# First feed-forward: the place of the next block's output projection in TensorE's order

## The chip, the cores and the metric

One core of a Trainium2 chip runs the whole program in one launch. The metric is the device time of one execution in microseconds (us). The engines are TensorE (PE, whose weight loads are shown as PEld), VectorE (DVE), ScalarE (ACT), GpSimd (POOL) and SyncE (SP, which issues DMAs). Each runs its own instructions in order, and they meet at semaphores.

## The reference, cut to what matters

The program is two transformer layers over 2048 tokens of 256 values: cross attention, a first feed-forward, a second cross attention with a small network, and a quantised feed-forward. The change lies in the first feed-forward, with the output projection of the first attention ahead of it and the query projection of the second attention behind it:

```python
# x: 2048 x 256; o: 2048 x 1024, the first attention's heads
x = x + (o @ Wo + bo + lora(o))            # output projection
h = square(relu(layernorm(x) @ W_fc.T))    # expansion, 256 -> 1024
y = h @ W_proj.T                           # contraction, 1024 -> 256
mem = 0; spikes = 0
for _ in range(5):                         # leaky integrate and fire
    mem = 0.9 * mem + y - (mem > 1)
    spikes += (mem > 1)
x = x + spikes / 5
q = layernorm(x) @ Wq + bq                 # queries of the second attention
```

## The kernel before, in words

The function `first_ffn` (line 1213) works on four blocks of 512 tokens; all of it is unrolled. The instructions of each engine are written out by hand in the order in which the engine takes them; there is no planner.

TensorE has six kinds of steps. `project(b)` (line 1278) multiplies the attention's result with the output weights into banks 0 and 1: four token tiles, each with 8 multiplications of 256 columns (in float32 each counts as two in the trace) and one more for the low-rank part. `turn_x(which, b)` transposes the normalised block into banks 2 and 3; `which` is 0 for the feed-forward and 1 for the queries. `expand(b)` (line 1301) makes eight column blocks of 128 features, alternately in banks 4 and 5; a bank is free again once ACT's relu has read it (`relu_ready`), and from block 2 on the expansion also waits for `q_done`, since the queries use the same banks. `contract(b)` (line 1316) starts only when all eight squares of its block are there (`h_done`) and writes banks 6 and 7, one per half of the block. `query(b)` multiplies for the queries. The order is:

```python
for b in range(BLOCKS):
    turn_x(0, b)
    if b + 1 < BLOCKS:
        project(b + 1)
    expand(b)
    contract(b)
    if b >= 1:
        turn_x(1, b - 1)
        query(b - 1)
```

ScalarE copies the turned block to SBUF (`copy_xT`), takes eight relus per block (`relus`, line 1381), copies the two halves of the contraction's result (`copy_y`, line 1395), and starts the queries' rounding. Between the relus it takes the square roots for the normalisations (`root`, line 1371): each waits until DVE has written the variances of that block (`sq_in`), and gives the root back (`sq_out`). There are eight such roots in a fixed order, norm(0,0), norm(0,1), norm(1,0), norm(0,2), norm(1,1), norm(0,3), norm(1,2), norm(1,3). `root(b - 1)` in block b belongs to norm(1, b - 1) and stands behind the third relu in blocks 1 and 2 and behind the last in block 3. `root(b + 1)` belongs to norm(0, b + 1) and stands behind the third relu in block 0 and behind the seventh in blocks 1 and 2.

GpSimd squares each relu (line 1365); it has two relu buffers to read from. VectorE runs, for each block, `add_out(b + 1)` (adds the projection to x), `norm(0, b + 1)`, `spikes(b)` (two halves of 14 instructions; from block 1 on `queries(b - 1)` stands between the halves), and `norm(1, b)` (lines 1492 to 1498). `norm(1, b)` needs the x that `spikes(b)` has written. SyncE stores the queries once DVE has split them into three parts (line 1252).

Of the kernel before, what the change touches and what calls it, by code (L numbers as in the profile page):

```python
# [29 lines left out]
BLOCKS = TOK // BLK  # L30
# [1182 lines left out]
def first_ffn(nc, I, S, mem, sem, tail):  # L1213
# [5 lines left out]
    with ExitStack() as ctx:  # L1219
# [25 lines left out]
        @block.sync  # L1245
        def _(sp):
            tail.sp(sp)
            for v in range(BLOCKS * DCH):
                b, c = v // DCH, v % DCH
                sp.wait_ge(q_done, v + 1)  # L1250
                for part in range(3):
                    sp.dma_start(S.qc[part, 2 * c:2 * c + 2, :, b * BLK:(b + 1) * BLK].rearrange("g r n -> (g r) n"),
                                 qc[:, c, part, :]).then_inc(q_stored[c], 16)
            for c in range(DCH):
                sp.wait_ge(q_stored[c], 16 * 3 * BLOCKS)
# [10 lines left out]
        @block.tensor  # L1266
        def _(pe):
            def turn_weights():
                pe.wait_ge(w_in, 16 * 4)

                pe.wait_ge(x_added, 2)
                for g in range(WT_UNITS):
                    for k, src in enumerate(turn_of(g)[0]):
                        last = nc.tensor.transpose(ps[:, g, k * P:(k + 1) * P], src, mem.ident[:])
                    last.then_inc(w_turned, 1)
                pe.wait_ge(w_ready, WT_UNITS)

            def project(b):

                if b == BLOCKS - 1:  # L1280
                    pe.wait_ge(tail.done, tail.count)
                for k in range(2):
                    if b >= 1:
                        pe.wait_ge(x_added, 2 * (b - 1) + k + 1)
                    for t in range(b * TPB + 2 * k, b * TPB + 2 * k + 2):
                        out = ps[:, k, (t % 2) * D:(t % 2 + 1) * D]
                        cols = slice(t * P, (t + 1) * P)
                        for p in range(PAIRS):
                            nc.tensor.matmul(out, mem.attn0[:, p, cols], mem.wo[:, p, :], start=(p == 0), stop=False)  # L1289
                        last = nc.tensor.matmul(out, mem.ipaT[:, cols], mem.ipaU[:], start=False, stop=True)  # L1290
                    last.then_inc(out_ready, 1)

            def turn_x(which, b):

                pe.wait_ge(xn_ready[which], TPB * (b + 1))
                for i in range(DCH):
                    for t in range(TPB):
                        last = nc.tensor.transpose(ps[:, 2 + i, t * P:(t + 1) * P], xn[:, which, t, i * P:(i + 1) * P], mem.ident[:])
                    last.then_inc(x_turned[which], 1)

            def expand(b):
                pe.wait_ge(xnT_ready[0], DCH * (b + 1))
                if b >= 2:

                    pe.wait_ge(q_done, DCH * (b - 1))
                for f in range(NF):
                    v = b * NF + f
                    if v >= 2:

                        pe.wait_ge(relu_ready, v - 1)  # L1310
                    for i in range(DCH):
                        last = nc.tensor.matmul(ps[:, 4 + v % 2, :], fcT[:, i, f * P:(f + 1) * P], xnT[:, 0, i, :],  # L1312
                                                start=(i == 0), stop=(i == DCH - 1))
                    last.then_inc(h_ready, 1)

            def contract(b):
                pe.wait_ge(h_done, NF * (b + 1))
                for k in range(2):
                    if b >= 1:
                        pe.wait_ge(y_copied, 2 * b - 1 + k)  # L1320
                    for t in range(2 * k, 2 * k + 2):
                        for f in range(NF):
                            last = nc.tensor.matmul(ps[:, 6 + k, (t % 2) * D:(t % 2 + 1) * D], hT[:, f, t * P:(t + 1) * P], pjT[:, f, :],  # L1323
                                                    start=(f == 0), stop=(f == NF - 1))
                    last.then_inc(y_ready, 1)

            def query(b):

                pe.wait_ge(xnT_ready[1], DCH * (b + 1))
                pe.wait_ge(relu_ready, NF * min(b + 2, BLOCKS))  # L1330
                for c in range(DCH):
                    if b >= 1:
                        pe.wait_ge(q_done, DCH * b)
                    for i in range(DCH):
                        last = nc.tensor.matmul(ps[:, 4 + c, :], wq[:, i, c * P:(c + 1) * P], xnT[:, 1, i, :],
                                                start=(i == 0), stop=(i == DCH - 1))
                    last.then_inc(q_ready, 1)

            project(0)
            turn_weights()  # L1340
            for b in range(BLOCKS):
                turn_x(0, b)
                if b + 1 < BLOCKS:
                    project(b + 1)
                expand(b)
                contract(b)
                if b >= 1:
                    turn_x(1, b - 1)
                    query(b - 1)
            turn_x(1, BLOCKS - 1)  # L1350
            query(BLOCKS - 1)
# [15 lines left out]
        @block.scalar  # L1367
        def _(act):
            roots = Tally(sq_out)

            def root(b):
                act.wait_ge(sq_in, roots.n + 1)
                cols = slice(b * TPB, (b + 1) * TPB)
                roots.inc(nc.scalar.activation(tmp[:, 1, cols], tmp[:, 0, cols], ACT.Sqrt))

            def copy_xT(which, b):
                for i in range(DCH):
                    act.wait_ge(x_turned[which], DCH * b + i + 1)
                    nc.scalar.copy(xnT[:, which, i, :], ps[:, 2 + i, :]).then_inc(xnT_ready[which], 1)

            def relus(b):
                for f in range(NF):
                    v = b * NF + f
                    act.wait_ge(h_ready, v + 1)
                    if v >= 2:

                        act.wait_ge(h_done, v - 1)
                    nc.scalar.activation(relu[:, v % 2, :], ps[:, 4 + v % 2, :], ACT.Relu).then_inc(relu_ready, 1)  # L1388

                    if b >= 1 and f == (2 if b + 1 < BLOCKS else NF - 1):  # L1390
                        root(b - 1)
                    if b + 1 < BLOCKS and f == (6 if b else 2):
                        root(b + 1)

            def copy_y(b):
                for k in range(2):
                    act.wait_ge(y_ready, 2 * b + k + 1)
                    if b >= 1:
                        act.wait_ge(spiked, 2 * b - 1 + k)
                    nc.scalar.copy(y[:, k * BLK:(k + 1) * BLK], ps[:, 6 + k, :]).then_inc(y_copied, 1)  # L1400

            def queries(b):
                for c in range(DCH):
                    act.wait_ge(q_ready, DCH * b + c + 1)
                    if b >= 1:
                        act.wait_ge(q_stored[c], 16 * 3 * b)
                    nc.scalar.activation(qc[:, c, 0, :], ps[:, 4 + c, :], ACT.Identity, bias=bq[:, c:c + 1]).then_inc(q_part1, 1)

            act.dma_start(fc[:], I["L0_ffn_W_fc"].rearrange("(c p) d -> p c d", p=P)).then_inc(w_in, 16)
            act.dma_start(pj[:], I["L0_ffn_W_proj"].rearrange("(c p) f -> p c f", p=P)).then_inc(w_in, 16)  # L1410
            act.dma_start(wq[:], I["L1_xattn_Wq"].rearrange("(c p) n -> p c n", p=P)).then_inc(w_in, 16)
            act.dma_start(bq[:], I["L1_xattn_bq"].rearrange("(c p) -> p c", p=P), allow_slow_non_contiguous=True).then_inc(w_in, 16)
            root(0)
            for g in range(WT_UNITS):
                act.wait_ge(w_turned, g + 1)
                nc.scalar.copy(turn_of(g)[1], ps[:, g, :]).then_inc(w_ready, 1)
            for b in range(BLOCKS):
                copy_xT(0, b)
                relus(b)
                copy_y(b)  # L1420
                if b >= 1:
                    copy_xT(1, b - 1)
                    queries(b - 1)
            root(BLOCKS - 1)
            copy_xT(1, BLOCKS - 1)
            queries(BLOCKS - 1)
# [618 lines left out]
```

## Time and profile before

| | us |
|---|---|
| median of 3 runs | 2379.14 |
| lowest and highest | 2377.46, 2379.7 |
| the profiled execution's own time | 2379.4 |
| its span in the trace | 2377.6 |
| mean granted TensorE clock | 0.958 |

The profile is of one execution. Its page has the busy time of each engine; from the trace come the waits (who waited for whom), a timeline in order of time, in which neighbouring instructions of one kind are merged, and the busy time in chosen stretches. Times in the timeline count from the start of the span. The first feed-forward lies between about 1209 and 1458 us. In a timeline row the bracket at the end tells how long the engine was idle before it and what ended the idling. PEclk is the clock that was granted to TensorE as a share of 2.4 GHz.

### The profile page before, as it was taken

What the parts mean: (1) busy time and instruction counts of PE and PEld (TensorE: products, weight loads), DVE (VectorE), ACT (ScalarE), POOL (GpSimd) and SP (SyncE); (2) the same over time, 40 slices, a digit from 0 to 9 for tenths busy, and PEclk for the clock granted to TensorE, in tenths of its full rate; (3) what the DMA queues carried; (4) which work ended last, traced back from release to release, by engine and by line L of the source; (5) the groups of instructions that cost most, each with busy time, mean ns of one, the idle gap of its engine ahead of it and who ended that gap; (6) DMA issues with size and microseconds to landing.
All of it is one profiled execution on the core that took longest, in us unless ns stands there. A gap on an engine that the chain in (4) does not pass through costs nothing. (4 is left out here: it accounts for less than half of the span.)

```text
span 2377.6 us, 50938 instructions
## 1 busy us (share of the span) xinstructions
PE 2182.5 (92%) x18996; PEld 1131.2 (48%) x18996; DVE 1715.9 (72%) x3178; ACT 1147.3 (48%) x1321; POOL 655.9 (28%) x355
## 2 busy tenths in 40 slices
PE   7898999999999999999989993999999999999927
PEld 4354444444444444455566661444444444346416
DVE  5634777777777777777725775898988989544494
ACT  1112355555555555555521220577777777822591
POOL 0001255555555555555521212000000000050000
PEclk9999899999999999999989995899999999999968
DMA  6421401111111111110010005500211200010001
GB/s 204 181 94 38 101 10 42 40 42 40 42 40 42 40 42 40 42 40 11 10 50 0 14 14 96 75 12 15 51 25 35 45 11 7 12 45 0 0 0 36
DMA packets 102748, 100.03 MB, mean 42 GB/s; under 512 B 45788, under 2 KB 79042, under 8 KB 102564
## 3 DMA queue, kind: packets, MB, share of 16 engines
q1 hardware_dynamic: 90182, 84.60, 13.9%
q10 hardware_dynamic: 12382, 12.65, 2.4%
q8 instruction: 156, 2.56, 0.5%
q14 instruction: 28, 0.23, 0.0%
HBM read 60.01 MB, written 24.62 MB: 36 GB/s over the span
## 5 line engine op out<-in xcount | busy, mean ns | idle before, releaser
L1083 DVE TENSOR_REDUCE a_peaks<-ps 128x1 f32<-128x400 f32 (+1 forms) x2048 | 1053.2, 567 | 244.9 <-PE ps L963 227.6
L1150 ACT ACTIVATE a_probs<-ps 128x1024 f32<-128x1024 f32 x800 | 797.1, 1022 | 542.5 <-PE ps L1002 485.3
L1002 PE MATMUL ps<-a_qst,a_kst 97*32 97x512 bf16 (+2 forms) x6336 | 762.7, 382 | 9.5 <-ACT a_probs L1150 3.1
L963 PE MATMUL ps<-a_kst,a_qst 96*32 96x401 bf16 (+1 forms) x6144 | 721.6, 346 | 39.7 <-POOL a_outs L880 17.6
L1015 PE MATMUL ps<-a_probs,a_vst 128*64 128x512 f32 (+2 forms) x3328 | 666.5, 592 | 0.6 <-ACT a_probs L1150 0.6
L963 PEld LDWEIGHTS ps<-a_kst,a_qst 96*32 96x32 bf16 (+1 forms) x6144 | 264.9, 100 | 438.0 <-DVE a_peaks L1083 247.1
L1002 PEld LDWEIGHTS ps<-a_qst,a_kst 97*32 97x32 bf16 (+2 forms) x6336 | 306.3, 103 | 260.9 <-issue 79.9
L822 POOL TENSOR_TENSOR a_sums<-a_sums,a_probs 128x1024 f32<-128x1024 f32 x128 | 315.5, 2465 | 240.8 <-ACT a_probs L1150 240.8
L1015 PEld LDWEIGHTS ps<-a_probs,a_vst 128*64 128x64 f32 (+2 forms) x3328 | 193.0, 123 | 85.1 <-issue 37.2
L865 POOL TENSOR_TENSOR attn<-a_outs,a_recip 128x512 f32 (+1 forms) x16 | 20.5, 1279 | 613.5 <-DMA a_recip<-rows 613.5
L822 DVE TENSOR_TENSOR a_sums<-a_sums,a_probs 128x1024 f32<-128x1024 f32 x128 | 159.6, 1247 | 31.7 <-ACT a_probs L1150 31.7
L1132 ACT CAST a_qst<-ps 1x512 f32 (+1 forms) x128 | 73.8, 577 | 112.1 <-PE ps L972 87.6
L822 POOL TENSOR_TENSOR a_sums<-a_probs 128x1024 f32<-128x1024 f32 x32 | 75.4, 2355 | 175.3 <-PE ps L1023 175.3
L1772 PE MATMUL ps<-downT_q,f_up 128*128 128x256 f32 x192 | 43.9, 393 | 54.3 <-DVE f_up L1919 54.3
L820 POOL TENSOR_TENSOR a_sums<-a_sums,a_probs 61x512 f32<-61x512 f32 x64 | 81.1, 1267 | 3.7 <-ACT a_probs L1148 1.1
L865 POOL TENSOR_TENSOR qs_attn<-qs_attn,a_recip 128x512 f32 (+1 forms) x32 | 65.0, 2032 | 42.3 <-DMA a_recip<-rows 42.2
L972 PEld LDWEIGHTS ps<-identb,a_shifts 128*64 128x64 bf16 (+1 forms) x512 | 38.3, 103 | 74.7 <-DVE a_peaks L1083 44.8
L1365 POOL TENSOR_TENSOR f_hT<-f_relu 128x512 f32<-128x512 f32 x32 | 34.6, 1080 | 136.5 <-ACT f_relu L1388 136.5
L1772 PEld LDWEIGHTS ps<-downT_q,f_up 128*128 128x128 f32 x192 | 38.0, 198 | 60.6 <-issue 55.1
L1323 PE MATMUL ps<-f_pjT,f_hT 128*128 128x256 f32 x256 | 56.3, 381 | 7.5 <-POOL f_hT L1365 7.5
L1289 PE MATMUL ps<-wo,qs_attn 128*128 128x256 f32 x256 | 61.7, 397 | 0.9 <-PEq L776 0.9
L1388 ACT ACTIVATE f_relu<-ps 128x512 f32<-128x512 f32 x32 | 19.1, 596 | 84.7 <-PE ps L1312 66.7
(256 smaller groups left out, 1857.2 us busy)
## 6 DMA issues: line engine op xcount, KB each, us to landing
a_qst<-qs_attn SPq DMA_DIRECT2D x44, 256.0 KB
a_recip<-rows SPq DMA_DIRECT2D x64, 128.0 KB, 2.9
a_vst<-values SPq DMA_DIRECT2D x40, 192.0 KB
a_kst<-keys SPq DMA_DIRECT2D x36, 200.0 KB
keys<-ks SPq DMA_DIRECT2D x8, 800.0 KB, 3.4
values<-vs SPq DMA_DIRECT2D x12, 512.0 KB, 2.7
a_qst<-queries SPq DMA_DIRECT2D x18, 256.0 KB
a_recip<-rows SPq DMA_DIRECT2D x64, 64.0 KB, 2.1
```

What stands on the lines that cost most here:

```text
L820: ops.tensor_tensor(sums[a][rows, j, :], sums[a][rows, j, :], probs[rows, c % ring, 0, :], ALU.add).then_inc(sums_added[a], 1)
L822: ops.tensor_tensor(sums[a][:], first if k == 0 else first[:], probs[:, c % ring], ALU.add).then_inc(sums_added[a], 1)
L865: nc.gpsimd.tensor_tensor(attn[:, cols], attn[:, cols] if own_sum else outs[:], recip[:], ALU.mult).then_inc(attn_done, 1)
L963: ins = nc.tensor.matmul(ps[m0:m0 + narrow, bank, 0:PIECE], qst[0:p1_rows, par, j, 0, query:query + narrow], kst[0:p1_rows, par, j, 0, at: ...
L1002: ins = nc.tensor.matmul(ps[m0:m1, S_BANKS + 2 * (st % 2) + q, :], kst[0:rows, par, j, stack, c * P + m0:c * P + m1], qst[0:rows, par, j, ...
L1015: ins = nc.tensor.matmul(ps[width * j:width * (j + 1), O_BANK, :], vst[0:k, par, c, width * j:width * (j + 1)], probs[0:k, slot, 0 if c == ...
L1083: nc.vector.tensor_reduce(peaks[:, j * TPB + t, quarter:quarter + 1], ps[:, bank, 0:PIECE], AX.X, ALU.max).then_inc(look_reduced, 1)
L1132: nc.scalar.copy(qst[shift:shift + 1, par, j, last_stack, bass.ds(b * BLK, BLK)], ps[shift:shift + 1, bank, :]).then_inc(shifted, 1)
L1150: nc.scalar.activation(probs[0:k, st % ring], ps[0:k, S_BANKS + 2 * (st % 2):S_BANKS + 2 * (st % 2) + 2, :], ACT.Exp, scale=scale).then_in ...
L1289: nc.tensor.matmul(out, mem.attn0[:, p, cols], mem.wo[:, p, :], start=(p == 0), stop=False)
L1323: last = nc.tensor.matmul(ps[:, 6 + k, (t % 2) * D:(t % 2 + 1) * D], hT[:, f, t * P:(t + 1) * P], pjT[:, f, :], start=(f == 0), stop=(f == ...
L1772: last = nc.tensor.matmul(ps[:, u % 8, (t % 2) * D:(t % 2 + 1) * D], up[:, f, t * P:(t + 1) * P], mem.downT[:, f, :], start=(f == 0), stop ...
```

## The change

In TensorE's order the call of `project(b + 1)` moves from ahead of `expand(b)` to behind it. In ScalarE's order `root(b + 1)` moves from between the relus to behind the last of them, ahead of the copies of the contraction's result. The place of `root(b - 1)` and everything else stay.

```diff
@@ TensorE @@
             for b in range(BLOCKS):
                 turn_x(0, b)
+                expand(b)
                 if b + 1 < BLOCKS:
                     project(b + 1)
-                expand(b)
                 contract(b)
@@ ScalarE, in relus(b) @@
                     if b >= 1 and f == (2 if b + 1 < BLOCKS else NF - 1):
                         root(b - 1)
-                    if b + 1 < BLOCKS and f == (6 if b else 2):
-                        root(b + 1)
@@ ScalarE @@
                 copy_xT(0, b)
                 relus(b)
+                if b + 1 < BLOCKS:
+                    root(b + 1)
                 copy_y(b)
```

## Rows read from the trace of the kernel before

**Rows 1.** Busy part of the page: busy us, share of the span, instructions.
```profile
PE 2182.5 (92%) x18996; PEld 1131.2 (48%) x18996; DVE 1715.9 (72%) x3178; ACT 1147.3 (48%) x1321; POOL 655.9 (28%) x355
```

**Rows 2.** Stretches: length, PE, PEld, DVE, ACT, POOL busy, PEclk, DMA share, GB/s.
```profile
1269.20:1315.38 46.18, 44.23 (x177) 32.66 (x177) 29.81 (x61) 7.11 (x14) 8.31 (x8) 1.00 0.00 1
1315.38:1366.91 51.53, 48.80 (x192) 35.03 (x192) 35.19 (x72) 9.45 (x18) 8.31 (x8) 1.00 0.05 16
1366.91:1406.82 39.91, 35.14 (x120) 22.03 (x121) 30.89 (x51) 9.35 (x17) 9.62 (x8) 0.96 0.06 21
```

**Rows 3.** PE's waits, 1209 to 1460: waiter, awaited, total us, times, longest.
```profile
PE ps L1298 <- DVE f_xn L1451: 17.6, 1, 17.6
PE ps L1323 <- POOL f_hT L1365: 7.5, 4, 2.0
```

**Rows 4.** Timeline, PE, blocks 0 to 2: start, us, engine, line, operation, count.
```profile
1269.20 14.08 PE L1323 MATMUL ps<-f_pjT,f_hT 128*128 128x256 f32 x64 [1.80 <-POOL f_hT L1365]
1283.11 1.04 PE L1298 MATMUL ps<-ident,f_xn 128*128 128x128 f32 x8
1283.99 3.62 PE L1289 MATMUL ps<-wo,qs_attn 128*128 128x256 f32 x16
...
1299.53 13.90 PE L1312 MATMUL ps<-f_xnT,f_fcT 128*128 128x512 f32 x32
1315.38 14.08 PE L1323 MATMUL ps<-f_pjT,f_hT 128*128 128x256 f32 x64 [1.95 <-POOL f_hT L1365]
...
1331.11 3.70 PE L1335 MATMUL ps<-f_xnT,f_wq 128*128 128x512 f32 x8 [0.78 <-ACT f_xnT L1379]
```

**Rows 5.** Timeline, DVE's spikes and statistics of block 0, ACT's root.
```profile
1277.02 0.43 DVE L1464 TENSOR_SCALAR f_count<-f_y 128x512 f32<-128x512 f32 x1 [12.88 <-ACT f_y L1400]
...
1295.98 0.69 DVE L1472 SCALAR_TENSOR_TENSOR x_sb<-f_count,x_sb 128x512 f32<-128x512 f32 x1
...
1298.56 0.17 DVE L78 TENSOR_SCALAR f_tmp<-f_mv 128x4 f32<-128x4 f32 x1
...
1304.88 0.60 ACT L1388 ACTIVATE f_relu<-ps 128x512 f32<-128x512 f32 x1 [1.12 <-POOL f_hT L1365]
...
1305.37 0.20 ACT L1374 ACTIVATE f_tmp<-f_tmp 128x4 f32<-128x4 f32 x1
```

**Rows 6.** Timeline, block 3: expansion straight behind the turn, spikes beside squares.
```profile
1386.18 1.04 PE L1298 MATMUL ps<-ident,f_xn 128*128 128x128 f32 x8
...
1388.61 0.69 DVE L1486 TENSOR_TENSOR f_qc<-f_qr,f_qc 128x512 bf16<-128x512 f32 x1
1389.34 0.43 DVE L1464 TENSOR_SCALAR f_count<-f_y 128x512 f32<-128x512 f32 x1
...
1389.41 15.61 PE L1312 MATMUL ps<-f_xnT,f_fcT 128*128 128x512 f32 x32 [2.19 <-issue]
...
1393.77 1.25 POOL L1365 TENSOR_TENSOR f_hT<-f_relu 128x512 f32<-128x512 f32 x1 [26.91 <-ACT f_relu L1388]
...
1394.16 1.41 DVE L1466 SCALAR_TENSOR_TENSOR f_decayed<-f_member,f_y 128x512 f32<-128x512 f32 x1
...
1396.47 0.60 ACT L1388 ACTIVATE f_relu<-ps 128x512 f32<-128x512 f32 x1 [1.12 <-POOL f_hT L1365]
...
1400.58 1.04 POOL L1365 TENSOR_TENSOR f_hT<-f_relu 128x512 f32<-128x512 f32 x1 [0.49 <-ACT f_relu L1388]
...
1402.20 0.69 DVE L1472 SCALAR_TENSOR_TENSOR x_sb<-f_count,x_sb 128x512 f32<-128x512 f32 x1
```

**Rows 7.** Timeline, PE, the first multiplications of the projection in block 0.
```profile
1236.82 4.76 PE L1289 MATMUL ps<-wo,qs_attn 128*128 128x256 f32 x16
```

**Rows 8.** Stretches behind two gaps of PE, columns as in rows 2.
```profile
1389.40:1392.80 3.40, 3.39 (x4) 1.48 (x5) 3.23 (x6) 0.00 (x0) 0.00 (x0) 0.51 0.32 99
1443.90:1450.80 6.90, 6.22 (x13) 3.39 (x14) 0.00 (x0) 1.62 (x3) 0.00 (x0) 0.50 0.01 2
```

## The prediction

> **What bounds the kernel now.** I read the busy part of the page first: TensorE (PE) is busy for 92% of the span [rows 1], so in this stage too a microsecond of PE time, or of PE idling, is a microsecond of the kernel, unless another engine's result ends the stage. Next the busy time by block, cut where each contraction starts [rows 2]: blocks 1 and 2 have 1.95 and 2.73 us of PE idling in 46.18 and 51.53 us, block 3 has 4.77 in 39.91. Then PE's waits [rows 3]: four waits of the contraction for the last square of POOL, 7.5 us in all, and 17.6 us in one piece at the end of the stage, where PE waits for the last normalisation. VectorE (DVE) ends the stage, but its last chain starts from the last contraction; whatever delays that contraction delays the end by the same amount.
>
> Last, the timeline, for the two chains that the change sets against each other. PE's chain in block 1 [rows 4]: contraction of block 0 (start 1269.20), turn, projection, expansion (1299.53), contraction of block 1 (1315.38). DVE's chain [rows 5]: the spikes of block 0 can start only after the first half of that contraction (1277.02) and end at 1296.67; the variances for the root of norm(1, 0) are out at 1298.73. ScalarE (ACT) takes this root behind the third relu of block 1's expansion, at 1305.37. So the root's input lies ready for 6.64 us before ACT comes to it. That reserve exists because the 15.5 us of projection stand ahead of the expansion (1283.99 to 1299.53).
>
> **The change part by part.** I count from the start of the preceding contraction as 0, with 1269.20 for block 1 and 1366.91 for block 3, whose order is the model of the new block 2.
>
> *What goes.* The projection of blocks 1 to 3 now runs while the last relu and square of blocks 0 to 2 finish, so three of the four waits in [rows 3] go: 1.80 and 1.95 us [rows 4], and 1.95 taken for the third: 5.7 us. Block 3 projects nothing and keeps its wait. The projection itself changes place only: 64 multiplications of 256 columns and 8 short ones per block, 15.54 us either way; it issues no DMA, and nothing of SP's or POOL's queue changes order.
>
> *A gap behind the turn.* The projection also hid ACT's two copies of the turned block. Without it the expansion waits for them, as the query does today: 0.78 us [rows 4]. It comes in blocks 0 and 1 (1.6 us). Block 0 today starts its projection at half clock (4.76 us for the first 16 multiplications, against 3.62) [rows 4, 7] and loses 1.14; the expansion takes over this start, at 1.71 by the row of block 3 (below), 0.6 more. Block 0: -1.80 + 0.78 + 0.6 = -0.4 us.
>
> *The root of norm(1, 0) in block 1, the main term.* The expansion starts at 13.91 (turn) + 1.04 + 0.78 = 15.73. Block 1 today has its third relu 5.35 after the start of the expansion and the root 5.84 after it [rows 4, 5], so ACT comes to the root at 21.6. Its input comes at 1298.73 - 1269.20 = 29.5 at the earliest, since the spikes depend on the contraction and not on what was moved. ACT takes its instructions in order: five relus stand behind the root, behind them POOL's squares and PE's expansion, which has two banks and can run ahead only to its fifth column block.
>
> The spikes will also take longer. In block 3, the one block where expansion and spikes already run together, the second half of the spikes takes 1389.34 to 1402.89, 13.55 us; both halves of block 0 take 19.65, so 9.83 each. Five squares of POOL start inside it (first and last in [rows 6]) and DVE instructions of 0.69 us become 1.41: (13.55 - 9.83) / 5 = 0.74 per square. Block 1 will have three squares before the halt: 2.2 us. The page "SBUF — State Buffer" of the Trainium skill, section "Who interferes with whom", says that a VectorE instruction with two SBUF inputs and a GpSimd instruction that reads SBUF block each other completely, the later one until the earlier is done. The trace agrees in kind (1.41 for 0.69); three whole squares of 1.04 would by that rule hold DVE for up to 3.1 us, and the sum below would be some 1.8 us higher over both blocks.
>
> So the input is there at 29.5 + 2.2 = 31.7; the root (0.20) and the fourth relu (0.60) end at 32.5, and PE gets its sixth column block then. Unhindered it would start it at 15.73 + 5/8 of 13.90 = 24.4. Halt: 8.1 us. After such a halt PE runs slowly: in block 3 a gap of 2.19 us was followed by 3.4 us at a granted clock of 0.51, the 1.2 GHz level [rows 8], and the expansion took 15.61 instead of 13.90: 1.7 us. Block 1: -1.95 + 0.78 + 8.1 + 1.7 = +8.6.
>
> *Block 2.* It gets the order that block 3 has today: contraction, turn, query, turn, expansion. There the expansion waits until DVE has split the queries (last instruction 1388.61, end 1389.30) and starts at 1389.41, 22.5 after the contraction, with a gap of 2.19 and 1.71 us of slow clock [rows 6]; today block 2 hides this behind its projection. Then the root again, which block 3 takes only behind its last relu but block 2 behind its third: relu at 1396.47, so ACT is at the root at about 30.1. Second half of the spikes: 22.4 + 9.83 + 2.2 = 34.5; statistics 2.06 (1296.67 to 1298.73, [rows 5]): 36.5; root and relu: 37.3. PE's sixth column block would start at 1405.02 - 5.21 - 1366.91 = 32.9. Halt: 4.4, and 1.7 of slow clock. Block 2: -1.95 + 2.19 + 1.71 + 4.4 + 1.7 = +8.1.
>
> *What is hidden.* The roots that move behind the relus (of norm(0, b + 1)) now stand ahead of the copies of the contraction's result. The addition (0.69) and statistics (2.1) after the projection put their input some 3 us after the start of the contraction, and the first copy is wanted 7.2 us after it (0.6 before 1277.02): 4 us of cover. The rest of that normalisation, some 2.7 us, ends at about 5.7, before the spikes at 7.8. If this cover were gone, DVE's spikes would slip by the excess, and the next root too. Block 3 and the tail keep their distances from the contraction of block 2, so the sum reaches the end undiminished.
>
> *Sum.* -0.4 + 8.6 + 8.1 = +16.3 us. The profiled execution took 2379.4 us (the median of the runs is 0.3 lower): 2395.7 us.
>
> **Unknown costs, both ends.** The trace shows no halt of 4 to 8 us in the middle of an expansion. Clock after a halt: nothing lost at the lower end (the gap of 0.78 is followed by full speed, [rows 4]), at the upper end 6.9 us at 0.50 as after the 17.6 us wait [rows 3, 8], 3.4 us lost; I take the nearer row, 1.7. Per square on DVE: 0 to 1.04 us, taken 0.74, measured for the same pair. Together: clock from -5.7 (both halts, the gap of 2.19, and block 0's 0.6) to +3.5, squares from -4.4 to +1.8. All at once would be 2385.6 to 2401.0; a gain is excluded as long as the root's place is reached first.
>
> **Rivals.**
> *The root's input is in time.* Then filling the bubble is all there is: -0.4 - 1.2 + 1.95 (block 2 keeps the wait for the queries and its slow clock) = +0.4, 2379.8 us, not slower. It decides if the variances are out by 23.6 in block 1 (0.8 before PE needs its bank), and today they come at 29.5, from a chain that the change doesn't shorten. For it speaks only that the trace shows no such wait today. 5%.
> *No slow clock:* the halts cost themselves alone, 2395.7 - 5.7 = 2390.0. Against it the gap of 2.19 in block 3. 8%.
> *A long slow clock:* 6.9 us at 0.50 after both halts, 2395.7 + 3.5 = 2399.2. For it speaks that the halts are longer than 2.19 us. 13%.
> *No contention:* the squares give way to DVE instead, 2391.3 us. Against it the 1.41 us instructions. 7%.
>
> **How the numbers follow.** The forecast has 67%: 2395.7, range 2388 to 2402, which takes in the two clock rivals and the one on contention, and above the upper bound of 2401.0 one microsecond for the spread of runs; what lies outside is the in-time case and the low ends of clock and squares together. What a measurement can tell from no change is 0.2%, 4.8 us. Only the in-time case lies within that: same 5%. Even all bubbles gone with no new gap would be -5.7 us: faster 1%. Slower 94%.
>
> **What would show it.** In the new trace: the sqrt activation of blocks 1 and 2 preceded by some 10 and 6 us of ACT idling released by DVE's variances; expansions of about 23.7 and 21.7 us, with PE idle 8 and 4 us inside, at the fourth relu; the contractions of blocks 0 to 2 without a wait; that of block 3 with its 1.8; blocks of about 54.8 and 59.6 us from contraction to contraction. It is wrong if the third relu's root finds its input ready, or if the halt is there and the end moves by much less, which would mean that something behind block 2 had slack that I took for none.

## The result, and the profile after

The changed kernel is slower: 2396.49 us (median of 4 runs, 2395.65 to 2398.3) against 2379.42 us, ratio 1.008 with a 95% interval of 1.006 to 1.0101. Measured a second time it gave 1.0089 (1.0074 to 1.0105). The forecast was 2395.7 us.

The busy part of the page, for [rows 1], and PE's waits in the stage, for [rows 3]:

```profile
span 2396.5 us, 50938 instructions
PE 2191.7 (91%) x18996; PEld 1135.7 (47%) x18996; DVE 1715.7 (72%) x3178; ACT 1147.6 (48%) x1321; POOL 656.9 (27%) x355
```

```profile
PE ps L1298 <- DVE f_xn L1451: 17.6, 1, 17.6
PE ps L1312 <- ACT f_relu L1388: 12.3, 2, 8.0
PE ps L1312 <- issue: 4.4, 2, 2.2
...
PE ps L1323 <- POOL f_hT L1365: 1.8, 1, 1.8
PE ps L1312 <- ACT f_xnT L1379: 1.5, 2, 0.8
```

Three of the four waits for the last square are gone (7.5 us have become 1.8). In their place the expansion (L1312) waits 12.3 us for relus, once more for the queries (4.4 in two waits; before, one of 2.2) and twice for the copies of the turned block. The 17.6 us at the end are the same.

The blocks from contraction to contraction, columns as in [rows 2], show where the time lies:

```profile
1271.43:1327.14 55.71, 46.97 (x177) 33.63 (x176) 32.20 (x66) 7.11 (x14) 8.90 (x8) 0.91 0.00 0
1327.14:1388.11 60.97, 53.67 (x193) 36.74 (x192) 36.01 (x72) 9.45 (x18) 9.13 (x8) 0.92 0.04 13
1388.11:1427.97 39.86, 35.10 (x121) 21.87 (x119) 34.26 (x64) 9.56 (x18) 9.50 (x8) 0.96 0.06 21
```

Block 1 is 9.5 us longer and block 2 9.4; block 3 is as before. From the first turn to the first contraction there are 33.95 us instead of 33.85, and from the last contraction to the first multiplication of the second attention 63.5 instead of 63.1. Together the stage is 19.4 us longer in this execution, which was the slowest of the four; by medians the difference is 17.1. The 2.1 us by which the stage starts later belong to the attention ahead of it: single runs of one kernel spread over some 10 us here, while the block lengths repeat to a few tenths wherever the clock is the same. So the blocks are what the experiments below are read by, and the times say only that nothing outside them turns the verdict.

The timeline of PE, for [rows 4]:

```profile
1240.13 15.92 PE L1312 MATMUL ps<-f_xnT,f_fcT 128*128 128x512 f32 x32 [0.68 <-ACT f_xnT L1379]
...
1271.43 13.98 PE L1323 MATMUL ps<-f_pjT,f_hT 128*128 128x256 f32 x64
1285.24 1.04 PE L1298 MATMUL ps<-ident,f_xn 128*128 128x128 f32 x8
1287.06 8.85 PE L1312 MATMUL ps<-f_xnT,f_fcT 128*128 128x512 f32 x20 [0.78 <-ACT f_xnT L1379]
1303.87 7.89 PE L1312 MATMUL ps<-f_xnT,f_fcT 128*128 128x512 f32 x12 [7.96 <-ACT f_relu L1388]
...
1349.53 10.52 PE L1312 MATMUL ps<-f_xnT,f_fcT 128*128 128x512 f32 x20 [2.18 <-issue]
1364.38 8.35 PE L1312 MATMUL ps<-f_xnT,f_fcT 128*128 128x512 f32 x12 [4.34 <-ACT f_relu L1388]
```

The expansions of blocks 1 and 2 are each cut in two behind the fifth column block (20 of 32 multiplications), with 7.96 and 4.34 us of standing still between. What holds it up is seen on ACT and DVE, for [rows 5] and [rows 6]:

```profile
1279.15 0.43 DVE L1464 TENSOR_SCALAR f_count<-f_y 128x512 f32<-128x512 f32 x1 [2.11 <-ACT f_y L1398]
...
1288.94 0.42 DVE L1464 TENSOR_SCALAR f_count<-f_y 128x512 f32<-128x512 f32 x1
...
1290.12 1.41 DVE L1467 SCALAR_TENSOR_TENSOR f_member<-f_y,f_decayed 128x512 f32<-128x512 f32 x1
...
1300.35 0.69 DVE L1472 SCALAR_TENSOR_TENSOR x_sb<-f_count,x_sb 128x512 f32<-128x512 f32 x1
...
1302.93 0.17 DVE L78 TENSOR_SCALAR f_tmp<-f_mv 128x4 f32<-128x4 f32 x1
```

```profile
1303.13 0.20 ACT L1374 ACTIVATE f_tmp<-f_tmp 128x4 f32<-128x4 f32 x1 [10.02 <-DVE f_tmp L78]
...
1363.64 0.20 ACT L1374 ACTIVATE f_tmp<-f_tmp 128x4 f32<-128x4 f32 x1 [6.39 <-DVE f_tmp L78]
```

ACT stands 10.02 us before the root of norm(1, 0), released by DVE's variances at 1303.10; before the change these had lain ready for 6.64 us. Behind the root stands the fourth relu, and for it PE waits.

### The profile page after: what moved, and what is told of

Same layout as the page of the kernel before. It is cut to its first block and busy times, and to the rows that moved or that the text cites. A ratio compares the mean times of both kernels' runs of the same rounds, so it can differ in the third digit from the quotient of the medians.

```text
span 2396.5 us, 50938 instructions
## 1 busy us (share of the span) xinstructions
PE 2191.7 (91%) x18996; PEld 1135.7 (47%) x18996; DVE 1715.7 (72%) x3178; ACT 1147.6 (48%) x1321; POOL 656.9 (27%) x355
## 5 line engine op out<-in xcount | busy, mean ns | idle before, releaser
L963 PE MATMUL ps<-a_kst,a_qst 96*32 96x401 bf16 (+1 forms) x6144 | 721.3, 347 | 39.7 <-POOL a_outs L880 17.6
L1312 PE MATMUL ps<-f_xnT,f_fcT 128*128 128x512 f32 x128 | 67.2, 688 | 18.1 <-ACT f_relu L1388 12.3
L1436 DVE TENSOR_TENSOR x_sb<-ps,x_sb 128x512 f32<-128x512 f32 x8 | 5.5, 692 | 94.4 <-PE ps L1290 94.4
```

The lines of the kernel that those rows point to most:

```text
L963: ins = nc.tensor.matmul(ps[m0:m0 + narrow, bank, 0:PIECE], qst[0:p1_rows, par, j, 0, query:query + narrow], kst[0:p1_rows, par, j, 0, at: ...
```

## The experiments

Theory: ACT now comes to the root of norm(1, b - 1) before DVE has its input ready, because the projection no longer runs ahead of the expansion. Rivals: the loss comes from other things that the projection had hidden (the queries' wait, the spikes beside the squares); or from the clock, or from something else that a root behind the third relu does. In each case the diff is against the changed kernel, and is cut to what matters.

**The root behind the last relu.**

```diff
-                    if b >= 1 and f == (2 if b + 1 < BLOCKS else NF - 1):
+                    if b >= 1 and f == NF - 1:
```

> The changed kernel with one thing more: root(b - 1) stands behind the last relu of every block instead of behind the third in blocks 1 and 2. Theory (the loss is the relus queued behind a root whose input is late): the waits of 8.0 and 4.3 us inside the expansions go, and with them the 2.6 and 3.0 us of slow multiplications behind them, 17.9 us in all: 2396.5 - 17.9 = 2378.6 us, block 1 about 45.2 and block 2 about 53.1 us from contraction to contraction, block 2 still with its 2.2 us wait for the queries. Rival (the loss is that the spikes now run beside POOL's squares, and the queries' wait): all of that stays, eight squares per block meet the spikes instead of three, so the time stays at 2390 us or above.

Measured: 2377.44 us against 2378.91 for the kernel before, ratio 0.9997 (0.9985 to 1.001). PE's timeline:

```profile
1284.41 14.00 PE L1312 MATMUL ps<-f_xnT,f_fcT 128*128 128x512 f32 x32 [0.78 <-ACT f_xnT L1379]
...
1313.79 13.98 PE L1323 MATMUL ps<-f_pjT,f_hT 128*128 128x256 f32 x64
...
1336.18 15.67 PE L1312 MATMUL ps<-f_xnT,f_fcT 128*128 128x512 f32 x32 [2.18 <-issue]
...
1367.22 13.98 PE L1323 MATMUL ps<-f_pjT,f_hT 128*128 128x256 f32 x64
...
1389.61 13.97 PE L1312 MATMUL ps<-f_xnT,f_fcT 128*128 128x512 f32 x32 [2.18 <-issue]
1405.57 15.77 PE L1323 MATMUL ps<-f_pjT,f_hT 128*128 128x256 f32 x64 [1.99 <-POOL f_hT L1365]
```

Both expansions run in one piece; block 1 takes 45.0 us (the first contraction starts at 1268.79), block 2 53.4. One line takes back the whole loss, although spikes and squares now overlap for the whole expansion and `root(b + 1)` keeps its new place. Without the halts the change is worth nothing measurable: what it fills (three waits for the last square) it gives back by the gaps behind the turns and, above all, in block 2 (block 0 is 0.3 us longer than before, block 1 1.2 shorter, block 2 1.9 longer). The last two rows show something more: the gap of 2.18 us in block 3 is followed by full speed here, and the same gap in block 2 by 1.7 us of slow multiplications. But block 3's 1.7 us come one step later: its contraction, behind a wait of 1.99 us, takes 15.77 us instead of 14.08.

**The spikes shortened**, the other end of the same wait.

```diff
-                    for _ in range(4):
+                    for _ in range(1):
                         step(nc.vector.scalar_tensor_tensor(dk, m, 0.9, yk, ALU.mult, ALU.add))
```

> The changed kernel with one instead of four further steps of the membrane in the spikes (3 x 3 instructions fewer per half, some 6.5 us; the counts are therefore not those of the reference). Root and orders as in the changed kernel. Theory (the halt is set by the end of VectorE's chain from the contraction over the spikes to the variances): the variances of norm(1, 0) are out at about 20 us after the contraction, before ScalarE comes to the root at 21.6, and those of norm(1, 1) at about 28 against 30.1, so there is no halt in either block: 45.0 and 53.4 us from contraction to contraction, as with the root behind the last relu; with some 6.5 us less in the tail the execution takes about 2372 us. Rival (a root behind the third relu holds up the expansion by its place alone): halts of 8 and 4 us stay, 2390 us.

Measured: 2372.43 us (one run). The root stands behind the third relu as in the changed kernel, and there is no halt:

```profile
1284.64 14.00 PE L1312 MATMUL ps<-f_xnT,f_fcT 128*128 128x512 f32 x32 [0.78 <-ACT f_xnT L1379]
1314.01 13.98 PE L1323 MATMUL ps<-f_pjT,f_hT 128*128 128x256 f32 x64
1336.40 13.97 PE L1312 MATMUL ps<-f_xnT,f_fcT 128*128 128x512 f32 x32 [2.18 <-issue]
1365.75 4.48 PE L1323 MATMUL ps<-f_pjT,f_hT 128*128 128x256 f32 x20
```

```profile
1290.59 0.20 ACT L1374 ACTIVATE f_tmp<-f_tmp 128x4 f32<-128x4 f32 x1
```

(The view ends inside the last row of PE.) ACT's root runs without a wait. Block 1 takes 45.0 us again, block 2 51.7: 1.7 less than expected, for the slow multiplications behind the gap of 2.18 are absent here. The place of the root costs nothing by itself; what costs is DVE's chain of contraction, spikes and statistics ending later than ACT comes to the root.

**Half the shift.** The first half of the projection ahead of the expansion, the second behind it. (That `project` now takes the halves to do is left out of the diff.)

```diff
                 turn_x(0, b)
+                if b + 1 < BLOCKS:
+                    project(b + 1, (0,))
                 expand(b)
                 if b + 1 < BLOCKS:
-                    project(b + 1)
+                    project(b + 1, (1,))
```

> Half the change: the first half of the projection (two tiles, 7.8 us) stands ahead of the expansion as before the change, the second half behind it as after it; the roots stay as in the changed kernel. Theory: the expansion of block 1 starts at about 22.7 us instead of 15.7 after the contraction, ScalarE comes to the root at 28.5, the input comes at 31.7, and only some 1.1 us of the halt are left; in block 2 ScalarE comes at 33.9 and nothing is left; the first half also covers the copies of the turned block and the queries' wait, the second half covers the last square. Sum -1.8 (block 0), -1.95 + 1.1 (block 1), -1.95 (block 2): 2379.4 - 4.6 = 2374.8 us. Rival (a root behind the third relu costs its halt wherever the expansion starts beside the spikes): -5.7 + about 12: 2386 us.

Measured: 2371.29 us, 3.5 less than expected, ratio 0.9969 (0.9957 to 0.998). PE, then ACT's root:

```profile
1295.97 8.75 PE L1312 MATMUL ps<-f_xnT,f_fcT 128*128 128x512 f32 x20
1305.21 5.42 PE L1312 MATMUL ps<-f_xnT,f_fcT 128*128 128x512 f32 x12 [0.49 <-ACT f_relu L1390]
```

```profile
1304.46 0.20 ACT L1376 ACTIVATE f_tmp<-f_tmp 128x4 f32<-128x4 f32 x1 [2.55 <-DVE f_tmp L78]
```

ACT's wait falls from 10.02 to 2.55 and PE's from 7.96 to 0.49 (1.1 expected), both by 7.47 us. Counted from the contraction, the expansion starts 6.8 us later and ACT comes to the root 6.7 us later; the rest is the root's input, which is out 0.75 us earlier (30.92 instead of 31.67), as two long instructions of the spikes, of 1.46 and 1.41 us, remain where there had been three. So ACT's wait is the time from its coming to the root to the end of DVE's chain, and PE's halt is that less the 2.06 us by which PE had run ahead, in both kernels. This version is faster than both kernels.

**Both together**: the half projection and the root behind the last relu.

> The half projection ahead of the expansion and the half behind it, and root(b - 1) behind the last relu of every block. Theory: no halt at all and no new gap; the three waits for the last square are gone and nothing takes their place: 2379.4 - 5.7 = 2373.7 us, blocks of 44.2 and 49.6 us from contraction to contraction. Rival (something of DVE's chain then ends last: norm(1, b - 1) is later by the five relus, and with it the next addition and the next spikes): the contraction's waits are gone but the spikes start late, 2376 to 2380 us.

Measured: 2368.51 us, 5.2 less than expected, ratio 0.9959 (0.9945 to 0.9972). The stretches, columns as in [rows 2]:

```profile
1266.70:1310.66 43.96, 43.96 (x177) 32.75 (x176) 30.86 (x66) 7.22 (x14) 9.06 (x8) 1.00 0.00 1
1310.66:1359.98 49.32, 48.54 (x194) 35.12 (x192) 35.23 (x72) 9.56 (x18) 8.45 (x8) 1.00 0.05 17
1359.98:1398.32 38.34, 33.39 (x121) 21.28 (x119) 33.57 (x56) 9.47 (x17) 10.18 (x8) 1.00 0.07 21
```

PE is busy for the whole of block 1, and block 2 keeps only the 0.78 us ahead of the query; the spikes aren't late. A second measurement:

> The half projection with the root behind the last relu a second time, against further runs of the kernel before. Theory: the stage is shorter by three waits for the last square (5.7 us) and what slow clock falls away (up to 1.7), 0.24 to 0.31% of the time, so a ratio of 0.997. Rival (the 0.41% of the first measurement is the size): 0.996 or below.

It gave 2366.76 us, ratio 0.9963 (0.9949 to 0.9977). The blocks repeat (43.96, 49.32). Between the first turn and the second attention the stage is 6.6 and 8.1 us shorter than before, more than the 5.7 of the three waits. In the first execution blocks 0 to 2 are 2.2 us shorter each, which makes up the 6.6. A wait costs more than its bracket shows: with a wait of 1.95 us behind it the expansion of block 1 took 15.85 us up to the contraction and the contraction 13.91 up to the turn, without it 13.73 and 13.81, which is 2.22 us less. Block 3, at 38.34, gives nothing: its 1.6 us come back behind it, where its contraction took 15.76 us instead of 14.08. In the second execution blocks 1 and 2 are 2.2 us shorter again and block 0 3.6, as its projection ran at full speed from the start (3.62 us for the first 16 multiplications instead of 4.76). By the ratios the gain is 9.8 and 8.8 us; whether the remaining 3.2 and 0.7 us are chance or come from elsewhere stays open. Both 0.997 and 0.996 lie within both intervals, so the times do not decide between theory and rival here.

**The halts filled** with multiplications whose result nobody reads.

```diff
+                    if f == 5 and b in (1, 2):
+                        pe.wait_ge(x_added, 2 * b + 2)
+                        for _ in range(17 if b == 1 else 8):
+                            nc.tensor.matmul(ps[:, 0, 0:D], mem.attn0[:, 0, 0:P], mem.wo[:, 0, :], start=True, stop=True)
                     if v >= 2:
                         pe.wait_ge(relu_ready, v - 1)
```

> The changed kernel with useless multiplications in the halts: ahead of the sixth column block of the expansion TensorE multiplies 17 times (block 1) and 8 times (block 2) 256 columns into bank 0, some 7.5 and 3.5 us, whose result nobody reads. The roots stay where they are, so ScalarE's waits stay at 10.0 and 6.4 us. Theory on the clock (TensorE is slow behind the halt because it stood still): the last three column blocks take 5.3 us instead of 7.9 and 8.35, 2396.5 - 5.6 = 2390.9 us. Rival (they are slow for another reason, such as waiting for banks and relus): 2396.5 us, unchanged.

Measured: 2392.84 us, 1.9 more than expected, ratio 1.0062 (1.0047 to 1.0077). ACT's waits are the same 10.02 and 6.39 us. The last three column blocks of block 1, first in the changed kernel, then with the halt filled (PEclk is the third number from the end):

```profile
1303.87:1311.60 7.73, 7.73 (x12) 3.33 (x13) 3.26 (x7) 1.63 (x3) 3.96 (x4) 0.68 0.00 0
```

```profile
1301.39:1306.70 5.31, 5.31 (x13) 2.44 (x14) 4.11 (x7) 1.63 (x3) 4.02 (x4) 1.00 0.00 0
```

The halt is as long and the speed behind it is full. Blocks 1 and 2 are 2.5 and 2.9 us shorter than in the changed kernel, 5.4 of the 5.6 expected. The slow stretch belongs to the standing still, not to banks or relus.

**ScalarE squares** the first three column blocks of blocks 1 and 2 instead of POOL. The diff shows ScalarE's part; POOL leaves these three out.

```diff
+                    if b in (1, 2) and f < 3:
+                        act.wait_ge(relu_ready, v + 1)
+                        act.wait_ge(h_done, v)
+                        nc.scalar.activation(hT[:, f, :], relu[:, v % 2, :], ACT.Square).then_inc(h_done, 1)
```

> The changed kernel with the first three squares of blocks 1 and 2 taken by ScalarE (a square activation behind each of the first three relus) instead of POOL, so that no square of POOL meets the second half of the spikes before the halt. Contention as measured (0.75 us per square of POOL): the second half of the spikes takes 9.8 us instead of 12.1, the root's input comes 2.25 us earlier in each of the two blocks, the halts shrink from 8.0 and 4.3 to some 5.7 and 2.1 us, and the time by 4.5 us or more against the changed kernel (a shorter halt may be followed by less slow clock). Rival (the spikes are longer for another reason than POOL, for example ScalarE's or TensorE's accesses): second half still 12.1 us, halts and time as in the changed kernel.

Measured: 2391.24 us, ratio 1.0059 (1.0042 to 1.0076). The second half of the spikes of block 0, and PE's wait for the relus:

```profile
1282.10 0.42 DVE L1470 TENSOR_SCALAR f_count<-f_y 128x512 f32<-128x512 f32 x1
...
1291.27 0.69 DVE L1478 SCALAR_TENSOR_TENSOR x_sb<-f_count,x_sb 128x512 f32<-128x512 f32 x1
```

```profile
PE ps L1312 <- ACT f_relu L1390: 7.9, 2, 5.7
```

The half takes 9.86 us instead of 12.10 (1288.94 to 1301.04 in the changed kernel). The halts are 5.7 and 2.1: shorter by 2.2 each. So POOL's squares lengthen the spikes, and this adds to the halt to the full amount. The blocks shrink unequally, to 53.99 (1.7 less) and 55.83 (5.1 less): behind the halt of 5.7 us the last three column blocks still took 8.40 us, behind that of 2.1 they ran at full speed (5.42).

**Block 2 in its old order**, blocks 0 and 1 in the new one with the root behind the last relu.

> Blocks 0 and 1 with the projection behind the expansion and root(b - 1) behind the last relu; block 2 as before the change (projection ahead of the expansion, root behind the third relu). Theory: block 1 at 45.0 us from contraction to contraction, block 2 back at 51.5, since the projection again hides the wait for the queries (2.2 us, and what slow clock follows it) and the last square is waited for again (1.95). Rival (the queries' wait is hidden anyway or comes from elsewhere): block 2 stays at 53.4.

Measured: 2377.41 us (one run), block 1 at 45.0, block 2 at 51.3. PE in block 2:

```profile
1348.88 13.90 PE L1312 MATMUL ps<-f_xnT,f_fcT 128*128 128x512 f32 x32
1364.59 3.72 PE L1323 MATMUL ps<-f_pjT,f_hT 128*128 128x256 f32 x16 [1.80 <-POOL f_hT L1367]
```

(The view ends inside the last row.) The queries' wait is hidden behind the projection again, and the wait for the last square is back.

**The changed kernel again.**

> The changed kernel a second time, for the slow stretches behind the gaps. Theory (how much of the multiplications behind a gap of a given length is slow is not fixed by the gap): halts of 8.0 and 4.3 us and the wait of 2.2 us again to a tenth, but the last three column blocks of blocks 1 and 2 anywhere between 5.4 and 8.4 us, and the first five of block 2 between 8.85 and 10.5. Rival (it is fixed by the place in the program): 7.9, 8.35 and 10.5 us again. Time in both cases within 4 us of 2396.5.

Measured: 2397.13 us. PE's expansions in blocks 1 and 2:

```profile
1285.07 8.85 PE L1312 MATMUL ps<-f_xnT,f_fcT 128*128 128x512 f32 x20 [0.78 <-ACT f_xnT L1379]
1301.89 8.32 PE L1312 MATMUL ps<-f_xnT,f_fcT 128*128 128x512 f32 x12 [7.97 <-ACT f_relu L1388]
1347.98 10.52 PE L1312 MATMUL ps<-f_xnT,f_fcT 128*128 128x512 f32 x20 [2.19 <-issue]
1362.83 6.88 PE L1312 MATMUL ps<-f_xnT,f_fcT 128*128 128x512 f32 x12 [4.33 <-ACT f_relu L1388]
```

The waits repeat to a hundredth; the multiplications behind the halts took 8.32 and 6.88 us, not 7.89 and 8.35.

## Why the prediction was right, and where it was not

*What goes:* three waits of 1.8 to 1.95 us, as said; all three are zero. Where nothing took their place (both together), a block became 2.2 us shorter by it.

*The gap behind the turn:* 0.68 and 0.78 us, as said. *Block 0:* forecast -0.4, measured +0.1. The expansion that takes over the slow start took 15.92 us, so it lost 2.0 and not 1.7.

*The root in blocks 1 and 2:* ACT's waits were forecast at some 10 and 6 us and are 10.02 and 6.39; the halts at 8.1 and 4.4 and are 7.96 and 4.34. That root and DVE's chain make them is shown from both ends, by moving the root and by shortening the spikes, each of which removes them.

*The spikes beside the squares:* 2.2 us for three squares forecast, 12.10 - 9.83 = 2.27 and, in block 2, 12.08 - 9.83 = 2.25 measured; taken away with the squares. The page "SBUF — State Buffer" of the Trainium skill, section "Who interferes with whom", has a VectorE instruction with two SBUF inputs and a GpSimd instruction that reads SBUF shut each other out. This case agrees in kind; the whole length of three squares, 3.1 us, was not reached.

*The queries' wait in block 2:* 2.18 us and 1.7 of slow clock, as forecast from block 3. But the second part is not a property of the place: in other executions the same gap was followed by full speed.

*The clock behind the halts is the term that missed.* I took 1.7 us each from the gap of 2.19 us. Against the 5.42 us at full speed, the changed kernel lost 2.5 and 2.9, and in its second execution 2.9 and 1.5: 2.4 on average, between my middle and the 3.4 of the upper end. That the halts are two and four times as long as that gap may be the reason, but it is not shown: the loss did not grow with the halt (3.0 behind 5.7 us, 2.5 and 2.9 behind 8.0). Mostly because of this term blocks 1 and 2 took 55.7 and 61.0 us, not 54.8 and 59.6, and the sum by the trace is 19.4 instead of 16.3. The total came closer (17.1 by medians) because the spread of the runs went the other way. In the second measurement the stage was 18.1 us longer and the medians 21.0 apart. So the mechanism was right and the size somewhat low, and that the time was hit within a microsecond is luck.

*What was hidden* stayed hidden: the root of norm(0, 1) ran 3.0 us after the start of the contraction, the first copy was taken 4.1 us later, and the spikes began 7.7 us after that start, with DVE idle for 2.11 us ahead of them. Block 3 kept its distances.

*The rivals:* that the root's input is in time did not happen in the changed kernel; with the root at this place it took spikes shorter by 6.5 us per half. No slow clock and no contention are refuted by the filled halts and by ScalarE's squares. The long slow clock was the nearest: its mechanism was the forecast's, and its size, 3.4 us per halt, was overstated by 1.0 where my 1.7 was understated by 0.7.

## What to carry to other kernels

A step that stands ahead of another on the busiest engine may give time to a chain on a third engine; before it is moved, look for waits that are at zero only because of it, and compare when the waiting engine arrives with when its input does, both from the same starting point. A small wait in the middle of an in-order queue stops all that stands behind it, so a result that nobody needs soon is best asked for behind the work that others wait for. And a filler needn't be moved whole: half of the projection on each side hid the gaps on both sides, and with the root behind the relus the kernel became 0.4% faster than before the change.

## What the runs showed of the hardware

The granted clock behind a gap of TensorE of a given length is not fixed. The gap of 2.18 or 2.19 us in blocks 2 and 3 cost 1.7 us of slow multiplications in the expansion behind it in some executions and nothing in others (13.97 against 15.67 us for the same 32 multiplications, even in one execution). Behind 4.3 us the last 12 multiplications took 8.35 and 6.88 us (granted clock 0.64 and 0.78), behind 8.0 us 7.89 and 8.32 (0.68 and 0.64), behind 5.7 us 8.40 (0.63), behind 2.1 us of halt 5.42 (1.00). With the halt filled by useless multiplications to less than a microsecond of gap they took 5.42 both times.

Where a gap cost nothing, the loss often came behind the next one. In five profiled executions the expansion of block 3 ran at full speed behind its 2.18 us. In four of them (the root behind the last relu, both together, ScalarE's squares, the changed kernel again) the contraction of block 3, behind a wait of 1.99 us, then took 15.76 or 15.77 us instead of 14.08; in the fifth, half the shift, it took 14.08. In the other six, where that expansion was slow, the contraction ran at full speed behind 1.80 or 1.81 us. What decides between them the runs do not show.
